# A decoder layer on one core: the mixed attention's values as 17 interleaved rows of four heads

## The chip, the cores and the metric

The kernel runs on one core of a Trainium2 chip, as one program. The metric is the device time of the whole program in microseconds (us). Three runs of the kernel before took 3079.54, 3080.31 and 3084.54 us; the median is 3080.31.

## The reference, cut to what matters

The layer takes x (8 sequences of 512 tokens, 256 wide) and a context (8 sequences of 1601 tokens, 128 wide), all float32. It adds three parts to x, each behind a layer norm: a latent attention of 16 heads, a mixed attention, and a mixture of 7 experts. The change is in the mixed attention alone:

```python
q, k, v = heads(x @ Wq + bq), heads(x @ Wk + bk), heads(x @ Wv + bv)      # 16 heads of 16
y = softmax(causal(q @ k.T / 4)) @ v                                      # 512 queries, 512 keys
qc, kc, vc = heads(x @ Wcq + bcq), heads(ctx @ Wck + bck), heads(ctx @ Wcv + bcv)
y = y + softmax(qc @ kc.T / 4) @ vc                                       # 512 queries, 1601 keys
return y @ Wp + bp
```

Each softmax is divided by its sum of exponentials. The kernel gets that sum from the same matmul that weighs the values: beside a head's 16 values of a token it keeps columns of ones, and the product with the ones is the sum.

## The kernel before, in words

The layer is a row of stages, each a block of its own with one instruction stream for each engine; a stage begins when every engine has ended the one before. The stages are `prepare`, `latent_stage`, `latent_attention`, `cross_stage`, `mixed_attention`, `route_stage` and `expert_stage`. They hand their data on through DRAM. The order of work within a stage is written out by hand, and the engines wait for each other by semaphores.

**cross_stage** (from L814) loops over the 8 batches. A batch is 27 jobs on TensorE (PE), each into one of four slots of the PSUM tile `pJ`: 4 that transpose the context, 8 that make the context's keys, 7 that make the context's values (`cval`, two tiles of 128 tokens each, 13 tiles in all, the last one of 65 tokens), 6 for the tokens' queries, keys and cross queries (`split`), 2 for the tokens' values (`val`, two tiles each). A job may start when the job four places ahead of it has been read from its slot (`freed`). The output projection of the latent attention (`c_pO`) is put behind the first job. The layer norm of the tokens is cut into four parts between DVE's jobs (`NORM_AT`); the last part comes behind the first `cval` job. PE transposes the normed tokens (L165) inside the job with number 17 (`TURN_AT`), the sixth `cval` job, behind its matmuls; ACT copies the result, and the `split` jobs need the copy. The first job of a batch waits for all value adds of the batch before.

DVE writes the values: for each tile one add of the PSUM slot and the bias row into the SBUF tile `vx` (L1005), 256 elements a partition. `vx` has, for each of 17 tiles (4 of tokens, 13 of context) and each of 16 heads, 16 values and 16 ones. The ones are set once, by POOL, ahead of everything (L924); DVE and SP wait for that. SP stores `vx` to the DRAM tensor `v1`, for each group of four heads (a quad) on its own: when the context values are there, 8 DMAs (L898, L899), and when the token values are there, 4 (L908). SP issues its DMAs in the order of the program: loads for the next batch, keys, context values, splits, token values. DVE waits for a batch's stores of values before it overwrites `vx`. At the end of the stage SP waits for all stores (L920).

**mixed_attention** (from L1075) takes 32 steps, one for each batch and quad. A step has 17 chunks of keys, 4 of the tokens and 13 of the context. For a chunk PE makes the transposed scores of four heads (L1451), ACT the exponentials `prob` (L1363), and one chunk later PE multiplies the values with them (L1469): `v` is the stationary operand, 32 columns a head, `prob` the moving one, up to 512 columns, and each of the four heads writes its own 32 partitions of the PSUM tile `pY`. Of each 32, 16 are the weighed values and 16 the same sum of exponentials. Between these, PE makes the scores a second time in the other orientation for the next step, and DVE takes their maxima (L1284 to L1309). When the 4 token chunks are done, and again when the 13 context chunks are, ACT copies `pY`, PE transposes the copy, and DVE divides by the sum, which it reads from column 16 of 32 (L1319 to L1329). SP loads the operands two steps ahead, the values last (`load_v`, L1212 and L1213); its first load of the stage waits for the memset of the tile `ks` that DVE does first (L1272).

Of the kernel before, what the change touches and what calls it, by code (L numbers as in the profile page):

```python
# [5 lines left out]
F32 = mybir.dt.float32  # L6
# [807 lines left out]
def cross_stage(nc, g, i):  # L814


    with ExitStack() as ctx:
# [12 lines left out]
        vx = r.sb("c_vx", [P, CH, H1, 2 * HW], F32)  # L830
# [39 lines left out]
        def _(sp):  # L870
# [10 lines left out]
            def batch(b, follow):  # L881
# [14 lines left out]
                for q in range(QUADS):  # L896
                    view = g["v1"][b * QUADS + q].rearrange("p c (h n) -> p c h n", h=4)
                    sp.dma_start(view[:, TT:CH - 1], vx[:, TT:CH - 1, 4 * q:4 * q + 4, :]).then_inc(cvals_out, 16)  # L898
                    sp.dma_start(view[0:LAST, CH - 1], vx[0:LAST, CH - 1, 4 * q:4 * q + 4, :]).then_inc(cvals_out, 16)  # L899
# [6 lines left out]
                for q in range(QUADS):  # L906
                    view = g["v1"][b * QUADS + q].rearrange("p c (h n) -> p c h n", h=4)
                    sp.dma_start(view[:, 0:TT], vx[:, 0:TT, 4 * q:4 * q + 4, :]).then_inc(vals_out, 16)  # L908
# [8 lines left out]
            sp.wait_ge(cvals_out, B * 32 * QUADS)  # L917
            for t in range(3):
                sp.wait_ge(splits_out[t], B * 32)
            sp.wait_ge(vals_out, B * 16 * QUADS)  # L920

        @block.gpsimd
        def _(pool):
            nc.gpsimd.memset(vx[:, :, :, HW:2 * HW], 1.0).then_inc(ones_set, 1)  # L924
# [32 lines left out]
        def _(dve):  # L957
            dve.wait_ge(ones_set, 1)
            def batch(b):
# [20 lines left out]
                for n, job in enumerate(jobs):  # L980
# [13 lines left out]
                    if job[0] in ("cval", "val"):  # L994
                        if job[1] == 0:
                            done, each = (cvals_out, 32) if job[0] == "cval" else (vals_out, 16)
                            at_least(dve, done, b * each * QUADS)
                        at_least(dve, job_done, b * NJ + n + 1)
                        for a in range(2):
                            tile = 2 * job[1] + a  # L1000
                            if job[0] == "cval" and tile >= CT:
# [4 lines left out]
                                vx[0:rows, at, :, 0:HW], pJ[0:rows, n % 4, a * D:(a + 1) * D].rearrange("p (h n) -> p h n", h=H1),  # L1006
                                g["bias_row"][0:rows, row, :].rearrange("p (h n) -> p h n", h=H1), ALU.add)
# [67 lines left out]
def mixed_attention(nc, g):  # L1075
# [5 lines left out]
    with ExitStack() as ctx:  # L1081
# [8 lines left out]
        v = [r.sb(f"d_v_{k}", [P, CH, 4 * 2 * HW], F32) for k in range(K)]  # L1090
# [101 lines left out]
        def _(sp):  # L1192
# [17 lines left out]
            def load_v(it):  # L1210
                k = it % K
                sp.dma_start(v[k][:, 0:CH - 1, :], g["v1"][it][:, 0:CH - 1]).then_inc(in_v[k], 16)  # L1212
                sp.dma_start(v[k][0:LAST, CH - 1, :], g["v1"][it][0:LAST, CH - 1]).then_inc(in_v[k], 16)  # L1213
# [10 lines left out]
            for n in range(2):  # L1224
                sp.wait_ge(ks_set, n + 1)
# [4 lines left out]
            sp.wait_ge(ks_set, K)  # L1230
# [39 lines left out]
        def _(dve):  # L1270
            for k in range(K):
# [4 lines left out]
            def read(number):  # L1276
# [25 lines left out]
                elif kind == "tail":  # L1302
# [4 lines left out]
                    if number == last_of["cross", at]:  # L1307
                        dve.wait_ge(job_read, reads[number] + 1)
                        nc.vector.tensor_reduce(negm[k][:, SELF:2 * SELF], part[k][:, :, :], AX.X, ALU.min).then_inc(comb, 1)  # L1309
                        if at == 0:  # L1310
                            dve.wait_ge(comb, 1)
                            nc.vector.memset(part[0][:, :, NB - 1:NB], FAR).then_inc(ks_set, 1)
                            dve.wait_ge(ks_set, K + K)
# [684 lines left out]
```

## Time and profile before

| | |
|---|---|
| median of three runs | 3080.31 us |
| the profiled execution's own time | 3079.45 us |
| its span, from the first to the last instruction | 3077.7 us |
| mean granted clock of PE, as a share of full speed | 0.939 |
| busy: PE, DVE, ACT, POOL | 2764.8, 2132.1, 1565.5, 674.4 us |
| the value adds (L1005) | 136, from 792.8 to 1140.7 us |
| the value matmuls (L1469) | 4352 records, 545.8 us, from 1211.9 to 2653.6 us |
| DMA traffic | 389.27 MB, a mean of 126 GB/s |

PE is TensorE and PEld its weight loads; DVE is VectorE, ACT ScalarE, POOL GpSimd, SP SyncE, which here only issues DMAs. L1005 is line 1005 of the kernel. A float32 matmul of full precision is two records, one for each of its two passes. `cross_stage` runs from about 753 to 1154 us, `mixed_attention` from there to about 2657 us. A row of a timeline may merge instructions of the same kind that follow each other; its count stands behind the x, and its length is from the start of the first to the end of the last. In brackets stands how long the engine had been idle and what ended that.

### The profile page before, as it was taken

The numbers are of one execution on the slowest core, as the hardware profiler recorded it, in microseconds if no ns is written. First come the engines' busy times: TensorE is split into PE (matmuls) and PEld (weight loads), VectorE is DVE, ScalarE is ACT, GpSimd is POOL, SyncE is SP. The second block draws the span as 40 slices with busy tenths as digits, with TensorE's granted clock in tenths as the row PEclk, the third lists the DMA queues.
The fourth block names the chain that finished last, engine by engine and source line by source line (L and its number), as shares of the span: only waits on it lengthen the run. The fifth ranks groups of instructions, "written<-read, shape, count | busy, mean of one in ns | idle before, by whom it ended". The sixth has DMA issues, their size and how long they took to land. (4 is left out here: it accounts for less than half of the span.)

```text
span 3077.7 us, 49548 instructions
## 1 busy us (share of the span) xinstructions
PE 2764.8 (90%) x17954; PEld 1617.1 (53%) x17954; DVE 2132.1 (69%) x5062; ACT 1565.5 (51%) x2101; POOL 674.4 (22%) x729
## 2 busy tenths in 40 slices
PE   6979999997898878999999999999999999753497
PEld 5755555554665644444444444444444444343487
DVE  5758888885435436778878878888888888266453
ACT  1423333332222221777777777777777778410232
POOL 0017777776000001000000000000000000033322
PEclk8989999998999995999999999999999999865799
DMA  5874445543798886243343344244334432221253
GB/s 199 301 235 131 134 131 136 136 131 107 236 318 298 294 286 127 59 96 73 71 96 77 70 93 91 67 83 96 73 71 96 82 72 41 79 79 44 62 124 64
DMA packets 276612, 389.27 MB, mean 126 GB/s; under 512 B 50605, under 2 KB 166667, under 8 KB 272176
## 3 DMA queue, kind: packets, MB, share of 16 engines
q1 hardware_dynamic: 258544, 358.11, 43.4%
q0 software_dynamic: 8640, 11.58, 1.8%
q10 hardware_dynamic: 9216, 16.78, 1.5%
q8 instruction: 131, 2.15, 0.3%
q14 instruction: 81, 0.66, 0.1%
HBM read 225.33 MB, written 164.86 MB: 127 GB/s over the span
## 5 line engine op out<-in xcount | busy, mean ns | idle before, releaser
L1363 ACT ACTIVATE d_prob<-d_pS 128x1024 f32<-128x1024 f32 (+4 forms) x1088 | 1002.4, 953 | 395.9 <-PE d_pS L1451 210.0
L1294 DVE TENSOR_REDUCE d_part<-d_pM 128x1 f32<-128x512 f32 x1040 | 674.3, 686 | 70.1 <-PE d_pM L1422 47.9
L1469 PE MATMUL d_pY<-d_prob,d_v 128*32 128x512 f32 (+4 forms) x4352 | 545.8, 574 | 0.6 <-ACT d_prob L1363 0.6
L1451 PE MATMUL d_pS<-d_qc,d_kc 49*128 49x512 f32 (+1 forms) x1664 | 536.9, 458 | 8.3 <-ACT d_prob L1363 8.3
L1422 PE MATMUL d_pM<-d_kc,d_qc 48*128 48x512 f32 x1288 | 524.0, 467 | 11.0 <-DMA d_kc<-c1h 4.2
L708 ACT ACTIVATE b_prob<-b_pS 128x1024 f32<-128x1024 f32 (+3 forms) x256 | 180.1, 704 | 346.2 <-PE b_pS L761 346.2
L1422 PEld LDWEIGHTS d_pM<-d_kc,d_qc 48*128 48x128 f32 x1288 | 232.6, 191 | 215.3 <-DVE d_part L1294 139.8
L675 DVE RECIPROCAL b_rec<-b_pY 128x128 f32<-128x128 f32 x256 | 243.1, 952 | 50.0 <-PE b_pY L780 50.0
L1451 PEld LDWEIGHTS d_pS<-d_qc,d_kc 49*128 49x128 f32 (+1 forms) x1664 | 247.6, 183 | 40.2 <-ACT d_prob L1363 29.4
L655 DVE CUSTOM_DVE_ANT_0 b_masked<-b_pM,b_future 128x128 f32<-128x128 f32 (+3 forms) x512 | 220.9, 460 | 23.4 <-PE b_pM L742 17.5
L1263 POOL TENSOR_TENSOR d_z<-d_z,d_mean 128x256 f32<-128x256 f32 x32 | 23.4, 731 | 862.4 <-DVEq L1329 862.4
L1300 DVE CUSTOM_DVE_ANT_0 d_larger<-d_pM,d_rise 128x512 f32<-128x512 f32 x248 | 171.6, 692 | 44.5 <-DVE d_part L1294 32.9
L760 PE MATMUL b_pS<-b_q,b_k 128*128 128x512 f32 (+3 forms) x512 | 195.2, 382 | 0.0
L771 PE MATMUL b_pY<-b_prob,b_v 128*64 128x512 f32 (+3 forms) x1024 | 194.2, 458 | 0.7 <-POOL b_prob L611 0.7
L1289 DVE TENSOR_REDUCE d_negm<-d_pM 128x1 f32<-128x384 f32 (+1 forms) x256 | 153.7, 622 | 46.1 <-PE d_pM L1409 32.8
L1254 POOL TENSOR_TENSOR d_kd<-d_kc 128x1024 fp32r<-128x1024 f32 x31 | 73.6, 2374 | 508.3 <-DMA d_kc<-c1h 508.3
L760 PEld LDWEIGHTS b_pS<-b_q,b_k 128*128 128x128 f32 x512 | 97.3, 190 | 157.2 <-ACT b_prob L708 89.6
L761 PE MATMUL b_pS<-b_q,b_k 97*128 97x512 f32 (+3 forms) x512 | 167.7, 328 | 0.0
L611 POOL TENSOR_SCALAR_AFFINE_SELECT b_prob<-b_prob 128x256 f32<-128x256 f32 x256 | 104.2, 407 | 274.8 <-ACT b_prob L708 274.8
L1469 PEld LDWEIGHTS d_pY<-d_prob,d_v 128*32 128x32 f32 (+1 forms) x4352 | 86.2, 108 | 138.6 <-issue 109.3
L1356 ACT ACTIVATE d_rise<-d_pM 128x512 f32<-128x512 f32 x248 | 148.6, 599 | 0.2 <-PE d_pM L1416 0.2
L622 POOL TENSOR_TENSOR b_acc<-b_acc,b_prob 128x512 f32<-128x512 f32 (+1 forms) x128 | 128.9, 1007 | 10.7
(260 smaller groups left out, 4811.0 us busy)
## 6 DMA issues: line engine op xcount, KB each, us to landing
b_q<-q0h SPq DMA_DIRECT2D x128, 256.0 KB, 4.3
d_v<-v SPq DMA_DIRECT2D x32, 1024.0 KB
d_kc<-c1h SPq DMA_DIRECT2D x128, 200.2 KB, 6.8
v<-c_vx SPq DMA_DIRECT2D x32, 768.0 KB
q0h<-a_qh SPq DMA_DIRECT2D x16, 1024.0 KB, 4.6
q0l<-a_ql SPq DMA_DIRECT2D x16, 1024.0 KB, 7.5
b_q<-q0l SPq DMA_DIRECT2D x64, 256.0 KB, 4.1
z<-b_z ACTq DMA_DIRECT2D x64, 256.0 KB, 2.0
```

The source lines that it names most:

```text
L655: return nc.vector.tensor_tensor_reduce(masked[:, slot, lo:hi], pM[:, slot, lo:hi], future[:, S - w:S], -1.0, FAR, ALU.add, ALU.min, out)
L675: nc.vector.reciprocal(rec[k % 2][:, part], pY[:, 1, part]).then_inc(rec_done, 1)
L708: nc.scalar.activation(prob[k % 2][:, j, :, P * j:S], pS[:, j % 2, :, P * j:S], ACT.Exp, scale=HD ** -0.5).then_inc(exp_done, 1)
L760: nc.tensor.matmul(out, k1[b][:, P * j:P * (j + 1)], q1[k][:, h, P * j:S], start=True, stop=False)
L761: last = nc.tensor.matmul(out, k2[b][:, P * j:P * (j + 1)], q2[k][:, h, P * j:S], start=False, stop=True)
L771: last = nc.tensor.matmul(pY[h * LD:(h + 1) * LD, 0, P * j:S], v[keys(it)][:, j, :], prob[k % 2][:, j, h, P * j:S], start=j == 0, stop=j = ...
L1294: nc.vector.tensor_reduce(part[k][:, c, n:n + 1], pM[:, slot, :], AX.X, ALU.max, negate=True).then_inc(job_read, 1)
L1300: nc.vector.tensor_tensor_reduce(larger[:, :], pM[:, slot, :], rise[:, x % RISES, :], -1.0, FAR, ALU.add, ALU.min, part[k][:, c, 1:2]).the ...
L1363: nc.scalar.activation(prob[0:n, prob_slot(it, c), 2 * j:2 * j + 2, lo:S], pS[0:n, j, :, lo:S], ACT.Exp, scale=HW ** -0.5).then_inc(exp_do ...
L1422: nc.tensor.matmul(pM[:, slot, :], qc[k][half(a, PARTS), j, t * P:(t + 1) * P], kc[k][half(a, PARTS), j, n * S:(n + 1) * S], start=True, s ...
L1451: last = nc.tensor.matmul(pS[0:n, j, a, lo:S], keys[k][half(a, PARTS + 1), j, b * P:b * P + n], qry[k][half(a, PARTS + 1), j, lo:S], start ...
L1469: last = nc.tensor.matmul(pY[32 * h:32 * h + 32, lo:S], v[k][0:n, c, 32 * h:32 * h + 32], prob[0:n, prob_slot(it, c), h, lo:S], start=j == ...
```

## The change

The values are kept in another layout, with one row of ones in place of 16. For a tile of 128 tokens and a quad of heads there were 4 x (16 values + 16 ones) = 128 words a partition; now there are 17 x 4 = 68: for each of the 16 places in a head the values of the four heads side by side, then four ones. `vx` has the quad as its outer dimension, so that a quad's tiles follow each other without gaps; with that the stores of the four quads become one DMA each (3 a batch in place of 12), with runs of 12 x 272 = 3264 bytes for the context and 4 x 272 = 1088 bytes for the tokens in place of 512. `v1` has 17 x 68 words a partition in place of 17 x 128.

The value add writes 64 consecutive words for each quad, and reads both its inputs in the order quad, place, head, the heads 16 words apart. The value matmul takes 17 columns that are 4 words apart as its stationary operand, in place of 32 consecutive ones, and writes 17 of a head's 32 partitions of `pY`. ACT still copies, and PE still transposes, all 128 partitions of `pY`; so that the rest of them holds numbers, DVE sets `pY` to 0 once, as its first instruction of the stage, and the counts that SP and DVE wait for on that semaphore go up by one.

```diff
-        vx = r.sb("c_vx", [P, CH, H1, 2 * HW], F32)
+        vx = r.sb("c_vx", [P, QUADS, CH, HW + 1, 4], F32)
...
-                for q in range(QUADS):
-                    view = g["v1"][b * QUADS + q].rearrange("p c (h n) -> p c h n", h=4)
-                    sp.dma_start(view[:, TT:CH - 1], vx[:, TT:CH - 1, 4 * q:4 * q + 4, :]).then_inc(cvals_out, 16)
-                    sp.dma_start(view[0:LAST, CH - 1], vx[0:LAST, CH - 1, 4 * q:4 * q + 4, :]).then_inc(cvals_out, 16)
+                view = g["v1"][bass.ds(b * QUADS, QUADS)].rearrange("q p n -> p q n")
+                wide = 4 * (HW + 1)
+                sp.dma_start(view[:, :, TT * wide:(CH - 1) * wide],
+                             vx[:, :, TT:CH - 1, :, :].rearrange("p q c n h -> p q (c n h)")).then_inc(cvals_out, 16)
+                sp.dma_start(view[0:LAST, :, (CH - 1) * wide:CH * wide],
+                             vx[0:LAST, :, CH - 1, :, :].rearrange("p q n h -> p q (n h)")).then_inc(cvals_out, 16)
...
-                for q in range(QUADS):
-                    view = g["v1"][b * QUADS + q].rearrange("p c (h n) -> p c h n", h=4)
-                    sp.dma_start(view[:, 0:TT], vx[:, 0:TT, 4 * q:4 * q + 4, :]).then_inc(vals_out, 16)
+                sp.dma_start(view[:, :, 0:TT * wide], vx[:, :, 0:TT, :, :].rearrange("p q c n h -> p q (c n h)")).then_inc(vals_out, 16)
...
-            nc.gpsimd.memset(vx[:, :, :, HW:2 * HW], 1.0).then_inc(ones_set, 1)
+            nc.gpsimd.memset(vx[:, :, :, HW, :], 1.0).then_inc(ones_set, 1)
...
-                                vx[0:rows, at, :, 0:HW], pJ[0:rows, n % 4, a * D:(a + 1) * D].rearrange("p (h n) -> p h n", h=H1),
-                                g["bias_row"][0:rows, row, :].rearrange("p (h n) -> p h n", h=H1), ALU.add)
+                                vx[0:rows, :, at, 0:HW, :], pJ[0:rows, n % 4, a * D:(a + 1) * D].rearrange("p (q h n) -> p q n h", q=QUADS, h=4),
+                                g["bias_row"][0:rows, row, :].rearrange("p (q h n) -> p q n h", q=QUADS, h=4), ALU.add)
...
-        v = [r.sb(f"d_v_{k}", [P, CH, 4 * 2 * HW], F32) for k in range(K)]
+        v = [r.sb(f"d_v_{k}", [P, CH, HW + 1, 4], F32) for k in range(K)]
...
-                sp.dma_start(v[k][:, 0:CH - 1, :], g["v1"][it][:, 0:CH - 1]).then_inc(in_v[k], 16)
-                sp.dma_start(v[k][0:LAST, CH - 1, :], g["v1"][it][0:LAST, CH - 1]).then_inc(in_v[k], 16)
+                head = (CH - 1) * 4 * (HW + 1)
+                flat = v[k][:, :, :, :].rearrange("p c n h -> p (c n h)")
+                sp.dma_start(flat[:, 0:head], g["v1"][it][:, 0:head]).then_inc(in_v[k], 16)
+                sp.dma_start(flat[0:LAST, head:], g["v1"][it][0:LAST, head:]).then_inc(in_v[k], 16)
...
+            nc.vector.memset(pY[:, :], 0.0).then_inc(ks_set, 1)
             for k in range(K):
                 nc.vector.memset(ks[k][:, :, :].bitcast(F32), 1.0).then_inc(ks_set, 1)
...
-                    last = nc.tensor.matmul(pY[32 * h:32 * h + 32, lo:S], v[k][0:n, c, 32 * h:32 * h + 32],
+                    last = nc.tensor.matmul(pY[32 * h:32 * h + HW + 1, lo:S], v[k][0:n, c, :, h],
                                             prob[0:n, prob_slot(it, c), h, lo:S], start=j == 0, stop=c in (TT - 1, CH - 1))
```

Left out are the counts that go with it: those of the waits on `cvals_out` and `vals_out` (32 and 16 a batch in place of 128 and 64), those of the waits on `ks_set` (one more), and the size of `v1`.

## Rows read from the trace of the kernel before

**Rows 1.** The page's second part: PE's busy tenths in 40 slices of the span

```profile
PE   6979999997898878999999999999999999753497
```

**Rows 2.** Windows (busy us and count by engine, clock, DMA share, GB/s), cross_stage

```profile
900.00:950.00 50.00, 45.31 (x176) 31.11 (x176) 23.70 (x59) 12.92 (x23) 0.00 (x0) 1.00 0.93 306
```

**Rows 3.** The windows, a stretch of mixed_attention

```profile
2000.00:2600.00 600.00, 594.42 (x4664) 287.32 (x4661) 484.72 (x947) 469.20 (x588) 47.65 (x39) 1.00 0.37 79
```

**Rows 4.** Waits in cross_stage: who waited for whom, total us, times, longest

```profile
DVE c_x L968 <- PE c_pO L1036: 134.5, 8, 32.5
...
PE d_pM L1395 <- DMA d_ks<-s1h: 22.8, 1, 22.8
...
PE c_pJ L1061 <- ACT c_xnT L939: 6.0, 8, 0.8
PE c_pJ L1028 <- DVE c_vx L1005: 5.9, 7, 0.8
```

**Rows 5.** Timeline (start, length in us, engine, line, count), end of cross_stage

```profile
1140.40 0.76 DVE L1005 TENSOR_TENSOR c_vx<-c_pJ,bias_row 128x256 f32<-128x256 f32 x2 [0.97 <-PE c_pJ L1068]
...
1146.55 4.86 SPq L908 DMA_DIRECT2D v<-c_vx  x4
...
1154.88 0.91 DVE L1272 MEMSET d_ks<- 128x1024 f32 x1 [13.72 <-PEq L817]
```

**Rows 6.** The waits of SP's queue, cross_stage

```profile
SPq L920 <- DMA v<-c_vx: 2.5, 1, 2.5
```

**Rows 7.** Groups by form (count, busy us, mean ns, idle before), DVE and POOL

```profile
L1005 DVE TENSOR_TENSOR c_vx<-c_pJ,bias_row 128x256 f32<-128x256 f32 x128 | 45.3, 419 | 9.8 <-PE c_pJ L1068 9.8
...
L431 DVE TENSOR_TENSOR a_ql<-a_pQ,a_qh 128x512 fp32r<-128x512 f32 x64 | 42.8, 689 | 23.0 <-ACT a_qh L456 20.7 <-DVE mv_a L112 0.9
...
L1324 DVE TENSOR_TENSOR d_z<-d_pM,d_rec 128x256 f32<-128x256 f32 x32 | 13.6, 424 | 1.1
...
L924 POOL MEMSET c_vx<- 128x4352 f32 x1 | 3.7, 3724 | 2.6 <-POOLq L502 2.6
```

**Rows 8.** Timeline of one batch of cross_stage, DVE and PE

```profile
933.20 0.74 DVE L1005 TENSOR_TENSOR c_vx<-c_pJ,bias_row 128x256 f32<-128x256 f32 x2
933.86 1.38 DVE L131 TENSOR_SCALAR c_xn<-c_x,mv_c,rstd_c 128x256 f32<-128x256 f32 x4
...
936.99 1.04 PE L165 MATMUL c_pT<-ident,c_xn 128*128 128x128 f32 x8
...
939.21 1.13 PE L1061 MATMUL c_pJ<-c_xnT,xWq 128*128 128x512 f32 x2 [0.74 <-ACT c_xnT L939]
...
954.07 0.66 PE L1028 MATMUL c_pJ<-ident,c_ctx 128*128 128x128 f32 x4 [0.85 <-DVE c_vx L1005]
```

**Rows 9.** The windows, two stretches of the end of cross_stage

```profile
1127.00:1138.00 11.00, 11.00 (x30) 5.38 (x29) 4.09 (x6) 4.12 (x6) 0.00 (x0) 1.00 0.97 300
1142.00:1147.00 5.00, 0.00 (x0) 0.00 (x0) 0.00 (x0) 0.00 (x0) 0.00 (x0) 0.55 1.02 381
```

**Rows 10.** DMA issues by line (count, KB of each), cross_stage

```profile
v<-c_vx SPq DMA_DIRECT2D x32, 768.0 KB
```

**Rows 11.** Timeline of PE, short windows: strips of 32, of 64, full width

```profile
2001.51 0.64 PE L1469 MATMUL d_pY<-d_prob,d_v 128*32 128x512 f32 x4
...
2001.96 0.61 PE L1469 MATMUL d_pY<-d_prob,d_v 128*32 128x512 f32 x4
...
399.90 1.08 PE L771 MATMUL b_pY<-b_prob,b_v 128*64 128x512 f32 x4
...
400.38 0.60 PE L771 MATMUL b_pY<-b_prob,b_v 128*64 128x512 f32 x2
...
939.74 1.88 PE L1061 MATMUL c_pJ<-c_xnT,xWq 128*128 128x512 f32 x4
```

**Rows 12.** Groups of weight loads (count, busy us, mean ns, idle before)

```profile
L1469 PEld LDWEIGHTS d_pY<-d_prob,d_v 128*32 128x32 f32 (+1 forms) x4352 | 86.2, 108 | 138.6 <-issue 109.3
...
L1049 PEld LDWEIGHTS c_pJ<-xWcv,c_ctxT 128*128 128x128 f32 x192 | 35.8, 190 | 23.2 <-DVE c_cl L992 18.6
```

More of the change, by code:

```diff
@@ L916, in _ @@
             sp.wait_ge(keys_out, B * 64)
-            sp.wait_ge(cvals_out, B * 32 * QUADS)
+            sp.wait_ge(cvals_out, B * 32)
             for t in range(3):
                 sp.wait_ge(splits_out[t], B * 32)
-            sp.wait_ge(vals_out, B * 16 * QUADS)
+            sp.wait_ge(vals_out, B * 16)
         @block.gpsimd
         def _(pool):
-            nc.gpsimd.memset(vx[:, :, :, HW:2 * HW], 1.0).then_inc(ones_set, 1)
+            nc.gpsimd.memset(vx[:, :, :, HW, :], 1.0).then_inc(ones_set, 1)
         @block.scalar
@@ L996, in batch @@
                             done, each = (cvals_out, 32) if job[0] == "cval" else (vals_out, 16)
-                            at_least(dve, done, b * each * QUADS)
+                            at_least(dve, done, b * each)
                         at_least(dve, job_done, b * NJ + n + 1)
@@ L1224, in _ @@
             for n in range(2):
-                sp.wait_ge(ks_set, n + 1)
+                sp.wait_ge(ks_set, 1 + n + 1)
                 load_self(n)
@@ L1229, in _ @@
                 load_v(n)
-            sp.wait_ge(ks_set, K)
+            sp.wait_ge(ks_set, 1 + K)
             sp.wait_ge(kc_set, K)
@@ L1312, in read @@
                             nc.vector.memset(part[0][:, :, NB - 1:NB], FAR).then_inc(ks_set, 1)
-                            dve.wait_ge(ks_set, K + K)
+                            dve.wait_ge(ks_set, 1 + K + K)
                 elif kind == "turn":
@@ L1935, in decoder_layer @@
             "c1h": dram("c1h", [B * QUADS, 4 * HW, SCP], F32), "c1l": dram("c1l", [B * QUADS, 4 * HW, SCP], F32),
-            "v1": dram("v1", [B * QUADS, P, CH, 4 * 2 * HW], F32), "z1": dram("z1", [B * QUADS, P, TT * 4 * HW], F32),
+            "v1": dram("v1", [B * QUADS, P, CH * 4 * (HW + 1)], F32), "z1": dram("z1", [B * QUADS, P, TT * 4 * HW], F32),
             "slot_rows": dram("slot_rows", [SLOTS, ROW], F32),
```

## The prediction

> **What bounds the kernel now.** I read the slices of the page first: PE stands at 9 in nearly all of the stretch of mixed_attention and at 8 or 9 in that of cross_stage, the two stages that the change touches [rows 1]. Then busy time by stretch. In cross_stage PE is busy 45.31 of 50 us, at a granted clock of 1.00, with DVE at 23.70 and the DMA engines at a share of 0.93 [rows 2]; in mixed_attention it is busy 594.42 of 600 us, beside DVE 484.72, ACT 469.20 and DMA 0.37 [rows 3]. Both are held by PE. The waits tell what PE's few gaps in cross_stage hang on: ACT's copy of the turned tokens (6.0 us in 8 waits) and the last value add of the batch before (5.9 us in 7); no DMA is among them after the first batch [rows 4]. The DMA engines are nearly full there, but PE does not wait for them. One place is different: after the last batch only SP and the DMA engines are at work [rows 5, 6].
>
> So the 47% of the values' bytes that go (68 words in place of 128 for one tile and four heads) save time only at the end of cross_stage. Elsewhere the change counts by what it does to DVE's adds and to PE's weight loads.
>
> **The value adds (L1005).** There are 136, 17 a batch, 419 ns each [rows 7]. Count, elements and order stay; the reads change. Both inputs are now read across the four heads, each element 64 bytes from the one before, and the result is written contiguously. No row has such a read of this length. The nearest is L1324, also 256 elements, which reads runs of 16 with gaps between: 424 ns, so gaps between runs are free. The upper end is 689 ns, a tensor_tensor of 512 elements (L431), that is each element at the price of two [rows 7]. The change per add, d, lies between 0 and +0.27 us. I take +0.27: no two elements that follow each other are neighbours in memory, and that holds of no row with the low price.
>
> The Trainium skill (page "Vector Engine (DVE) Microarchitecture Reference", section 5.2) has a VectorE port at full rate only for runs of two or more adjacent words, and 1.75 to 2.5 ns per column where both sources hop at every element, against 1.05. By it d would be 0.18 to 0.37 us, and the term below 8 to 16 us. The row of 424 ns, whose runs are of 16, agrees with the first half of this; no row shows the second.
>
> How much of it is on PE's path: in a batch, DVE does the two adds of the first context job at 933.20 and then, at 933.86, the last part of the norm; PE turns the tokens at 936.99, ACT copies them, and the split matmuls start at 939.21, after a gap of 0.74 us that ends on that copy [rows 8]. PE comes to the turn only when the sixth context job has its PSUM slot, which the second job's adds free. So four adds lie ahead of the turn: 4d. The other nine run beside the turn, the copy and the splits, for which DVE, busy less than half of the time, has the slack [rows 2]. Then PE's first transposes of the next batch wait 0.85 us for the last two adds [rows 8]: 2d more. So 6d = 1.6 us a batch; in seven batches +11.2 us (0 at the lower end). The eighth is in the next term.
>
> **The end of cross_stage.** SP issues in order. It comes to the last four value DMAs at 1146.55, though the last adds, begun at 1140.40, are over at 1141.16; they take 4.86 us to issue and the next stage's first DVE instruction is at 1154.88 [rows 5]. SP waits 2.5 us for the last to land [rows 6], so the stage ends at 1146.55 + 4.86 + 2.5 = 1153.9. The DMA engines are full: 300 GB/s in the stretch of the context values' stores (512-byte runs), 381 GB/s in that of the splits (2 KB runs) [rows 9]. A batch stores 12 full context tiles, 4 x 768 KB [rows 10], and 4 token tiles, a third of that: 4.2 MB in all, at 300 GB/s 14 us. Now it is 2.2 MB in runs of 3264 and 1088 bytes; at the splits' rate 5.9 us. The engines would be done 8 us sooner, at 1145.8. The other limit is the last add: 1141.16 and 1.6 us for 6d, one issue (1.2 us, a quarter of 4.86) and the 2.5 us of landing, 1146.5. So -7.4 us; between -5.2 (the bytes alone: 2.0 MB at 381 GB/s) and -9 (the last add's limit with d = 0).
>
> **PE's weight loads (L1469).** The four heads sit in four column strips and run together: four matmuls start at 2001.51, the second pass of the four at 2001.96, 0.45 us on. Where all 128 columns are in use the step is 0.43 (4 matmuls in 1.88 us, the last one's own length of 0.59 taken off, by 3), and with strips of 64 columns 0.48 (399.90 to 400.38) [rows 11]. A full-width matmul hides its load and a strip does not: about 0.02 us for 32 columns and 0.05 for 64. The loads' own durations have the same slope: 108 ns for 32 columns, 190 for 128, 0.85 ns a column [rows 12]. 17 contiguous columns would save 15 x 0.85 = 12.8 ns a pass. 4352 records [rows 12], 8 a group, are 544 groups of two passes: 1088 x 12.8 = -13.9 us, nearly all of it kept, since PE is busy 99% of the stage [rows 3].
>
> But the columns are now four words apart, and no row has such a load. If each cost two, 17 would cost as 34: 2 x 0.85 = 1.7 ns more a pass, +1.9 us. The ends are far apart and no row is nearer to one than to the other; I take the middle, -6.0 us, and keep both. The matmul itself (512 moving columns) does not change with 17 rows of output in place of 32.
>
> The Trainium skill (page "SBUF — State Buffer", section "Door 1: The DMA port swizzle") says that SBUF has lines of 16 bytes and wants two hits a line for its full rate. The new load hits each line once, so by that rule the gain is mostly gone and the term goes toward +1.9 us. No row here shows it.
>
> **The rest.** POOL's memset of 4352 elements a partition (3724 ns, [rows 7]) becomes one of 272; DVE, which waits for it, waits 32.5 us for PE behind it [rows 4], so nothing is gained. A memset of pY (512 elements) goes ahead of DVE's memset of 1024 (0.91 us, [rows 5]), and SP's first load, and PE, which waits 22.8 us for that load [rows 4], come as much later: 0 to 0.9 us, I take +0.5. PE gets no wait of its own for it; it is ordered through the loads. SP issues 3 value DMAs a batch in place of 12, which is hidden but at the end. d_v's loads halve, and no wait names them.
>
> **Sum.** +11.2 - 7.4 + 0.5 - 6.0 = -1.7 us on the profiled execution (3079.45 us; its span is 3077.7): 3077.8. The median of the three runs is 3080.31, 0.9 more: 3079. A difference under 0.2% (6 us) can't be told from none here.
>
> **The rivals.**
> 1. PE's loads don't mind the step, the adds do: 11.2 - 7.4 + 0.5 - 13.9 = -9.6, 3071 us. For it: the load's price goes by columns in all rows. Against it: all of those are contiguous.
> 2. Neither minds: -9 + 0.5 - 13.9 = -22.4, 3058 us. For it: L1324's 424 ns. Against it: that row reads in runs.
> 3. Slower, by the strip loads. The four heads' weights now lie in the same 16 bytes of each partition, where four strips used to read four ranges side by side. If a load costs three columns' time for each of the 17 (43 ns in place of 27), the term is 1088 x 16 = +17.6 us, and with the others +21.9: 3102 us. It decides once that term is over +2 us, which is a little over two columns' time a column. For it: nothing hides the strips' loads [rows 11]. Against it: 17 columns start with a credit of 15.
> 4. The adds cost nothing and the loads are at double price: -9 + 0.5 + 1.9 = -6.6, 3074 us.
>
> **How the numbers follow.** The forecast's case, in which both patterns cost something and the end of the stage pays for it, has 0.42 (3072 to 3085, the two ends of the loads short of rival 1 and of rival 3); rival 1 0.20, rival 2 0.09, rival 3 0.22, rival 4 0.07. Half of rival 3 stays under 3092. So the range is 3062 to 3092. Faster by over 0.2%: rivals 1 and 2, half of rival 4 and 0.04 of the forecast's case, 0.36. Slower: rival 3 and 0.03 of the forecast's case, 0.25. Within: 0.39.
>
> **What would show it.** L1005's mean: about 690 ns if the adds pay, 420 if not, and a cross_stage batch longer by 1.6 us or not at all. From the last add's end to the next stage's first DVE instruction: 5 to 7 us, not 13.7. The step between the two passes of L1469: 0.44 us if the loads gain, 0.45 if not, 0.47 in rival 3, and the stretch of mixed_attention by -14 to +18 us. The forecast is wrong if PE comes to wait for a DMA in cross_stage, or if the granted clock in mixed_attention moves.

## The result, and the profile after

The changed kernel takes 3071.51 us (median of 7 runs, 3067.42 to 3079.3), the kernel before beside it 3080.11 us (7 runs, 3079.07 to 3089.63). The ratio is 0.997 with a 95% interval of 0.9956 to 0.9984: faster by 0.3%, with an interval that excludes no change. Measured once more beside 26 runs of the kernel before (e9 below) the ratio is 0.9983 (0.9974 to 0.9992), 0.17%: the sign stands, the size does not to a tenth of a per cent. The forecast was 3079.0 with a range of 3062 to 3092. The range held. "Within 0.2%" was the likeliest of the three outcomes at 0.39; the first measurement is not in it, the second is.

The profiled execution took 3071.38 us, 8.1 less than before; its span is 3069.3, 8.4 less. The value adds and the strips' weight loads after, by form (count, busy us, mean ns of one, idle before), answer to [rows 7, 12]:

```profile
L1005 DVE TENSOR_TENSOR c_vx<-c_pJ,bias_row 128x256 f32<-128x256 f32 x128 | 65.6, 577 | 7.3 <-PE c_pJ L1068 7.3
...
L1472 PEld LDWEIGHTS d_pY<-d_prob,d_v 128*17 128x17 f32 x4096 | 83.2, 117 | 132.7 <-issue 108.6 <-ACT d_y L1350 11.5 <-ACT d_prob L1366 9.0
```

An add went from 419 to 577 ns, a load from 108 to 117 although it has 17 columns in place of 32. The waits of cross_stage after, beside [rows 4] (us in all, times, longest):

```profile
DVE c_x L968 <- PE c_pO L1036: 133.3, 8, 31.4
...
PE c_pJ L1028 <- DVE c_vx L1005: 8.1, 7, 1.2
...
PE c_pJ L1061 <- ACT c_xnT L939: 6.0, 8, 0.8
...
PE c_pJ L1049 <- DVE c_vx L1005: 2.4, 8, 0.3
```

PE waits longer for the last adds of a batch (5.9 to 8.1 us) and has a new wait, at L1049 for the PSUM slot that an add has yet to free. The end of cross_stage, timeline (start, length, in brackets the idle time before), beside [rows 8, 5]:

```profile
935.66 1.07 DVE L1005 TENSOR_TENSOR c_vx<-c_pJ,bias_row 128x256 f32<-128x256 f32 x2
...
1146.90 1.06 DVE L1005 TENSOR_TENSOR c_vx<-c_pJ,bias_row 128x256 f32<-128x256 f32 x2 [0.65 <-PE c_pJ L1068]
1148.05 0.37 SPq L908 DMA_DIRECT2D v<-c_vx  x1
...
1151.93 0.48 DVE L1273 MEMSET d_pY<- 128x512 f32 x1 [3.97 <-PEq L817]
1152.62 0.91 DVE L1275 MEMSET d_ks<- 128x1024 f32 x1 [0.20 <-issue]
```

SP now comes to its last issue right after the last add, at 1148.05; it used to come 5.4 us late. One issue of 0.37 us stands for four of 4.86. DVE's idle time from the last add to the next stage is 3.97 us, it was 13.72. The span's difference can be laid out in stretches, each from one instruction to another in both traces:

| stretch | before | after | difference |
|---|---|---|---|
| start of cross_stage (what lies before it is untouched) | 753.11 | 754.12 | +1.0 |
| from there to the end of the last adds | 388.05 | 393.84 | +5.8 |
| from there to DVE's next instruction | 13.72 | 3.97 | -9.8 |
| from there to the first exp of mixed_attention (the memset of pY is in it) | 53.15 | 53.91 | +0.8 |
| first step, from its first exp to the second step's | 54.23 | 46.50 | -7.7 |
| second step's first exp to the 32nd's | 1356.93 | 1357.79 | +0.9 |
| from there to the end | | | +0.6 |

An "exp" is ACT's exponential of L1363, and a step is one batch and quad of `mixed_attention`. So in this pair of traces the change's own parts give +5.8 - 9.8 + 0.8 + 0.9 = -2.3 us. The +5.8 moves by a microsecond with the pair: the same stretch takes 386.7 to 388.05 us (mean 387.3) in the ten traces of this document whose adds read and write runs of 16, and 393.8 and 394.0 in the two of the changed kernel. By these it is +6.6, and the own parts are -1.5. A batch of `cross_stage` shows it best: 46.78 us from one to the next before, 47.65 after, in both traces of each. Most of the rest of the pair's 8.4 us is the first step, in which the change's own work is worth 0.03 us. Its rows show the clock (windows: length, busy us of PE, PEld, DVE, ACT, POOL, granted clock, DMA share, GB/s). Before:

```profile
1142.00:1155.00 13.00, 0.00 (x0) 0.00 (x0) 0.12 (x1) 0.00 (x0) 0.41 (x1) 0.52 0.90 309
...
1175.00:1205.00 30.00, 28.57 (x51) 13.77 (x51) 28.12 (x48) 0.00 (x0) 2.35 (x1) 0.50 0.77 148
1205.00:1235.00 30.00, 30.00 (x167) 16.61 (x167) 16.28 (x33) 14.06 (x19) 2.36 (x1) 0.51 0.57 117
```

and after:

```profile
1147.00:1152.00 5.00, 0.00 (x0) 0.00 (x0) 1.03 (x3) 0.00 (x0) 0.25 (x1) 0.95 0.67 248
...
1175.00:1205.00 30.00, 29.64 (x65) 15.45 (x64) 29.67 (x51) 0.00 (x0) 2.36 (x1) 0.50 0.63 95
1205.00:1235.00 30.00, 29.73 (x229) 15.40 (x230) 22.45 (x44) 21.86 (x28) 2.38 (x1) 0.87 0.52 101
```

PE idles at the end of cross_stage, and the granted clock falls from 1.00 to 0.50 (1.2 GHz). In the opening, up to 1205, PE and DVE are both nearly full, DVE with 28.12 and 29.67 of 30 us, so PE's half rate is not alone in holding it; e8 and e12 below show what a higher clock gives there. In the first step it costs: at 0.51 PE gets through 167 matmuls in 30 us, at 0.87 through 229. The clock was back at 1234.7 before and at 1212.9 after.

### The profile page after: what moved, and what is told of

It reads as the page before. It is cut to its first block and busy times, and to the rows that moved or that the text cites. A ratio compares the mean times of both kernels' runs of the same rounds, so it can differ in the third digit from the quotient of the medians.

```text
span 3069.3 us, 49344 instructions
## 1 busy us (share of the span) xinstructions
PE 2761.2 (90%) x17954; PEld 1616.5 (53%) x17954; DVE 2152.5 (70%) x5063; ACT 1564.8 (51%) x2101; POOL 670.6 (22%) x729
## 5 line engine op out<-in xcount | busy, mean ns | idle before, releaser
L1297 DVE TENSOR_REDUCE d_part<-d_pM 128x1 f32<-128x512 f32 x1040 | 673.4, 685 | 66.9 <-PE d_pM L1425 46.5
L1472 PE MATMUL d_pY<-d_prob,d_v 128*17 128x512 f32 (+4 forms) x4352 | 544.1, 572 | 0.6 <-ACT d_prob L1366 0.6
L1472 PEld LDWEIGHTS d_pY<-d_prob,d_v 128*17 128x17 f32 (+1 forms) x4352 | 88.4, 117 | 137.4 <-issue 108.6
```

Of the source, the lines that this page charges most:

```text
L1297: nc.vector.tensor_reduce(part[k][:, c, n:n + 1], pM[:, slot, :], AX.X, ALU.max, negate=True).then_inc(job_read, 1)
L1472: last = nc.tensor.matmul(pY[32 * h:32 * h + HW + 1, lo:S], v[k][0:n, c, :, h], prob[0:n, prob_slot(it, c), h, lo:S], start=j == 0, stop=c ...
```

## The experiments

Each ran beside the kernel before. They ran on two chips (e5, e6, e7 and e9 on one, the others on another; for the first seven runs of before and after it is not on record), so a ratio to the runs beside it is safer than a difference of two rows. Two theories stood against each other from the start: A, the change's own parts are worth a few us and the moment at which the clock comes back is a matter of each run; B, the kernel fixes that moment. "Clock back" is the end of the last half-rate stretch that begins before the first step is over; "drops" are later half-rate stretches of 6.8 us in mixed_attention up to 2600; "step" is the median distance from one step's first exp to the next. All four are worked out from the trace's records, the mean granted clock is over all runs of the row. In e4, e7, e9 and e10 the clock had been back once before, 6.8 us earlier than the last drop began: from 1207.1, 1217.4, 1214.2 and 1211.8.

| kernel | us (runs) | ratio, 95% | clock back | first step | drops | step | mean clock |
|---|---|---|---|---|---|---|---|
| before | 3077.7 (105) | | 1234.7 | 54.2 | 2 | 45.019 | 0.939 |
| e1 before again | 3080.64 (12) | 1.0012, 0.9997-1.0028 | 1239.7 | 58.0 | 0 | 45.025 | 0.938 |
| e2 memset | 3077.74 (12) | 0.9993, 0.9977-1.0009 | 1235.0 | 53.8 | 3 | 45.019 | 0.940 |
| e3 merged stores | 3074.00 (12) | 0.9987, 0.9973-1.0002 | 1237.4 | 57.5 | 1 | 45.020 | 0.941 |
| e5 narrow pass | 3067.30 (9) | 0.9964, 0.9947-0.9981 | 1212.5 | 46.6 | 1 | 44.827 | 0.941 |
| e7 32 columns in hops | 3096.56 (6) | 1.0064, 1.0050-1.0078 | 1231.1 | 50.1 | 2 | 45.435 | 0.939 |
| after | 3071.51 (7) | 0.9970, 0.9956-0.9984 | 1212.9 | 46.5 | 2 | 45.048 | 0.942 |
| e9 after again | 3072.43 (12) | 0.9983, 0.9974-0.9992 | 1227.8 | 49.8 | 0 | 45.042 | 0.942 |
| e6 add writes in hops | 3072.08 (12) | 0.9983, 0.9968-0.9997 | 1224.9 | 53.5 | 2 | 45.040 | 0.942 |
| e4 side by side | 3068.23 (12) | 0.9960, 0.9943-0.9978 | 1220.7 | 49.5 | 4 | 44.818 | 0.939 |
| e13 e4 again | 3064.91 (10) | 0.9955, 0.9936-0.9973 | 1233.8 | 57.1 | 2 | 44.823 | 0.940 |
| e8 e4 and idle work | 3064.13 (12) | 0.9960, 0.9940-0.9980 | 1207.0 | 46.6 | 1 | 44.811 | 0.942 |
| e12 more of it | 3068.21 (12) | 0.9973, 0.9962-0.9984 | 1233.9 | 57.0 | 0 | 44.817 | 0.942 |
| e10 before and idle work | 3073.39 (12) | 0.9994, 0.9978-1.0009 | 1225.5 | 49.9 | 3 | 45.000 | 0.942 |

**e1 and e2: the kernel before, and before with the memset.** e2 is

```diff
+            nc.vector.memset(pY[:, :], 0.0).then_inc(ks_set, 1)
             for k in range(K):
                 nc.vector.memset(ks[k][:, :, :].bitcast(F32), 1.0).then_inc(ks_set, 1)
```

with the counts of ks_set one higher.

> The kernel before, unchanged, for a second trace and its granted clocks. Theory A: of the change's 8.6 us, some 3 are its own work and the rest is the clock of the first step of mixed_attention, which rose to full rate at 1212.9 us after the change and at 1234.7 before; if that moment is chance, it lies anywhere between 1210 and 1240 here, and the runs spread by 5 us or more beside 3080. Rival B: the moment is fixed by the kernel; then it is at 1234.7 again within one step of 3.4 us, and most runs are at 3079 to 3080.

> The kernel before with only the memset of pY put ahead of the memset of ks, and the counts on that semaphore raised by one. Theory A: +0.7 us of work on the path to the first load (0.48 us and its gap), 3081, unless the clock's moment falls otherwise. Rival B: the shift of the opening by 0.7 us is itself what moves the clock's rise; then this kernel has the rise 20 us sooner and is at 3073.

Both are the kernel before as far as the time can tell. The moment of the clock, 1239.7 and 1235.0, speaks against both versions of theory B: in e1 it is 5 us later than in the first trace of the same kernel, and shifting the opening by 0.7 us (e2) did not bring it forward by 20. What counts is the spread: the 35 runs of before beside these went from 3064.11 to 3093.37 us, where the first three had lain within 5 us. Their granted clock goes with it: the three runs at 0.944 took 3064.11, 3066.93 and 3069.89 us, the two at 0.934 3091.74 and 3093.37. A line through the 117 runs of before whose clock is on record has a slope of 2.5 us per 0.001 of mean clock. e2's memset begins 13.64 us after the last add and the next one 0.69 us later, as after the change.

**e3: the stores alone.** All 128 words stay, in the order quads, tiles, heads, words, so that one issue stores four quads.

```diff
-                for q in range(QUADS):
-                    view = g["v1"][b * QUADS + q].rearrange("p c (h n) -> p c h n", h=4)
-                    sp.dma_start(view[:, 0:TT], vx[:, 0:TT, 4 * q:4 * q + 4, :]).then_inc(vals_out, 16)
+                sp.dma_start(view[:, :, 0:TT * wide], vx[:, :, 0:TT, :, :].rearrange("p q c h n -> p q (c h n)")).then_inc(vals_out, 16)
```

> The kernel before with only the stores of the values merged: vx with the quads outside, 3 stores a batch in place of 12, runs of 6144 and 2048 bytes, but still 128 words for a tile and quad, and the old matmul. Theory A: adds stay at 420 ns, the batch period at 46.78 us; at the end of cross_stage the same bytes go at the higher rate of long runs (4.2 MB at 381 GB/s in place of 300: 3 us less), so the distance from the last add to the first instruction of mixed_attention is 10 to 11 us in place of 13.7, in all 3077. Rival: the end is bound by SP's issues (4.86 us for the last four); then merging alone brings it to about 6 us, and all to 3073.

Its timeline at the end of cross_stage:

```profile
1140.48 0.76 DVE L1005 TENSOR_TENSOR c_vx<-c_pJ,bias_row 128x256 f32<-128x256 f32 x2 [0.97 <-PE c_pJ L1068]
1141.32 0.37 SPq L908 DMA_DIRECT2D v<-c_vx  x1
1150.77 0.91 DVE L1272 MEMSET d_ks<- 128x1024 f32 x1 [9.54 <-PEq L817]
```

The issue is no longer late, and the idle time falls from 13.72 to 9.54 us. The bytes are all still there, and from 1142 to 1147 the engines move 389 GB/s:

```profile
1142.00:1147.00 5.00, 0.00 (x0) 0.00 (x0) 0.00 (x0) 0.00 (x0) 0.00 (x0) 0.82 1.04 389
```

So merged stores are worth 4.2 us of the tail and halving the bytes the next 4.8 (e4, with the same 17 words and adds that cost nothing more, has 4.77 us of idle time). The 4.2 us lie between the two answers of the expectation and have two possible causes that e3 does not part: fewer issues, and longer runs. From 1127 to 1138 us, in the stretch of the context values' stores, the engines moved 390 GB/s in e3 and 300 before [rows 9].

**e4 and e13: 17 words of a head side by side.** This is the changed kernel with another order of the same 68 words: four heads, 17 words each. The bytes, the stores and the memset are those of the change; the adds read runs of 16 and the loads read neighbours.

```diff
-        vx = r.sb("c_vx", [P, QUADS, CH, HW + 1, 4], F32)
+        vx = r.sb("c_vx", [P, QUADS, CH, 4, HW + 1], F32)
...
-                    last = nc.tensor.matmul(pY[32 * h:32 * h + HW + 1, lo:S], v[k][0:n, c, :, h],
+                    last = nc.tensor.matmul(pY[32 * h:32 * h + HW + 1, lo:S], v[k][0:n, c, h, :],
```

> The change with the other order within a quad: 17 words a head side by side, the heads one after the other; same bytes, same stores, same memset. The add reads and writes runs of 16, the matmul's 17 columns are contiguous. Theory A: the adds are back from 577 to 424 ns and the batch period from 47.65 to 46.8 us (7 us in 8 batches); a load of 17 neighbouring columns takes 95 ns in place of 117 and the step between the two passes 0.44 in place of 0.456, 1088 x 14 ns = 15 us less in mixed_attention: 3050 at a like clock. Rival: the loads are not what holds the strips (the step has a floor of about 26 ns over the columns' 427), then only the adds come back: 3065.

> The kernel of e4 once more. By the time at equal granted clock it is 13 to 14 us ahead of the changed kernel, but its mean clock over 12 runs was 0.9390, where the changed kernel's was 0.9423 over 19. If that is a property of the kernel (shorter passes let the clock drop more often inside mixed_attention, 6.8 us at a time): mean clock 0.938 to 0.940, two or more such drops in the profile, 3066 to 3070 us. If it was the luck of the runs: mean clock 0.941 to 0.943, at most two drops, 3057 to 3064 us.

Groups by form in e4, then the end of its cross_stage in the timeline:

```profile
L1472 PEld LDWEIGHTS d_pY<-d_prob,d_v 128*17 128x17 f32 x4096 | 68.0, 95 | 133.9 <-issue 107.8 <-ACT d_y L1350 11.6 <-ACT d_prob L1366 11.0
...
L1005 DVE TENSOR_TENSOR c_vx<-c_pJ,bias_row 128x256 f32<-128x256 f32 x128 | 45.2, 416 | 9.8 <-PE c_pJ L1068 9.8
```

```profile
1141.06 0.76 DVE L1005 TENSOR_TENSOR c_vx<-c_pJ,bias_row 128x256 f32<-128x256 f32 x2 [0.97 <-PE c_pJ L1068]
...
1146.58 0.48 DVE L1273 MEMSET d_pY<- 128x512 f32 x1 [4.77 <-PEq L817]
```

The adds are back at 416 ns, the loads at 95. From the start of cross_stage (754.65) to the start of the last pair of adds are 386.4 us, after the change 392.8: the adds' hops cost 6.4 us there, and 0.3 more in the last pair. A step takes 44.82 us in place of 45.04: 0.23 x 32 = 7.2 us. The expectation had twice that, since it counted a load's price 1088 times; e5 shows why it is 544. With 0.8 us of tail to be given back, 13 us are to be had over the changed kernel. Over 22 runs of this kernel and 19 of the changed one the means are 3066.0 and 3072.6 us: 6.6 us came. The mean granted clock says where the others are, 0.9396 against 0.9423. That 0.0027 is 16 us more at half rate, which at the slope above is the missing 6 to 7 us. My expectation of e13 asked whether this was luck; 0.940 and two drops lie between its two answers. The two kernels never ran beside each other; against the runs of before beside each, the changed kernel's clock (e9) is 0.0026 up, e4's 0.0002 down and e13's 0.0009 up. Why this order gets less clock stays open.

**e5: the narrow pass alone.** Layout, adds and transfers as before, with the memset of pY as in e2; each pass takes the first 17 of a head's 32 columns.

```diff
-                    last = nc.tensor.matmul(pY[32 * h:32 * h + 32, lo:S], v[k][0:n, c, 32 * h:32 * h + 32],
+                    last = nc.tensor.matmul(pY[32 * h:32 * h + HW + 1, lo:S], v[k][0:n, c, 32 * h:32 * h + HW + 1],
```

> The kernel before with the clearing of d_pY (0.48 us), where each pass of the values takes only the first 17 of a head's 32 columns, which lie side by side; layout, adds and transfers are as before, so this is the loads' part alone. Both theories: the distance from pass to pass falls from 453 to 441 ns (15 columns less at 0.8 ns), a load from 108 to 95 ns, the L1005 add stays at 417-419 ns. Theory A (the moment at which the clock comes back after cross_stage is a matter of each run, and what a shorter pass gives is about half of itself): 3071 to 3078 us, a step of mixed_attention at 44.8 us where it was 45.02, the clock back anywhere in 1205 to 1240. Theory B (the narrower passes themselves bring the clock back earlier): back before 1222 as in the two kernels with 17 columns, and 3066 to 3072 us.

**e7: 32 columns in hops.** The interleaved order with all 32 rows: `vx` and `v` are `[..., 2 * HW, 4]`, and the pass writes 32 rows of pY.

> The interleaved order with all 32 rows kept (16 values, 16 ones), so a pass loads 32 columns that lie 16 bytes apart; bytes as before the change. If a column in hops costs twice one side by side (1.7 ns against 0.85): pass to pass 427 + 54 = 481 ns, a step of mixed_attention about 45.5 to 46.1 us, time 3088 to 3115 us. If a column costs the same in hops and the changed kernel's 456 ns has another cause: 453 to 458 ns and 3076 to 3084 us.

With these two the price of a column can be read. Loads by form, in e5 and then in e7:

```profile
L1470 PEld LDWEIGHTS d_pY<-d_prob,d_v 128*17 128x17 f32 x4096 | 68.3, 95 | 132.4 <-issue 108.9 <-ACT d_y L1348 11.6 <-ACT d_prob L1364 8.3
```

```profile
L1472 PEld LDWEIGHTS d_pY<-d_prob,d_v 128*32 128x32 f32 x4096 | 110.5, 146 | 133.0 <-issue 107.9 <-ACT d_y L1350 11.6 <-ACT d_prob L1366 9.9
```

Side by side 32 columns take 108 ns and 17 take 95: 0.87 ns a column. In hops of 16 bytes 32 take 146 and 17 take 117: 1.93 ns. The distance between the starts of a group's two passes (medians of some 400 groups between 1300 and 2600 us) has the same slopes: 453 and 441 ns side by side, 0.8 a column, 483 and 456 in hops, 1.8. A group is the eight records of one chunk, four heads and two passes. One row shows it for a whole group, e7 above and e5 below:

```profile
2003.06 1.09 PE L1472 MATMUL d_pY<-d_prob,d_v 128*32 128x512 f32 x8
```

```profile
2003.42 1.05 PE L1470 MATMUL d_pY<-d_prob,d_v 128*17 128x512 f32 x8
```

But the distance from a group's first pass to PE's next operation falls by the same 12 ns (996 to 984), not by 24. And from PE's operation before a group to its first pass it is 397 ns in e2, 401 in e5 and 401 in e7, which does not follow the load's 108, 95 and 146 ns. The load of a group's first pass is hidden and only that of the second is exposed. So the price of a load counts 544 times and not 1088, and 544 x 12 ns = 6.5 us; e5's step is 0.19 us shorter than e2's, x 32 = 6.1 us. e5's median is 10 us below e2's; of the other 4 the clock explains 1.5 (0.9407 against 0.9401 over the runs, at 2.5 us per 0.001), and the rest lies within the two intervals (e2 and e5 ran on different chips as well). The clock came back at 1212.5, as theory B had it, but the band of theory A, 1205 to 1240, holds that too. e7's 483 ns and 3096.56 us are what two columns' time for one had forecast (481 ns, 3088 to 3115 us). Its step is 0.42 us longer than e2's, x 32 = 13 us, and its 8.59 us of idle time at the end of cross_stage repeat e3's finding on the bytes.

**e6: where an add's hop lies.** The order of the walk is turned round: sources in a row, the result in hops of 4 words.

```diff
-                                vx[0:rows, :, at, 0:HW, :], pJ[...].rearrange("p (q h n) -> p q n h", q=QUADS, h=4),
+                                vx[0:rows, :, at, 0:HW, :].rearrange("p q n h -> p q h n"), pJ[...].rearrange("p (q h n) -> p q h n", q=QUADS, h=4),
...
```

> The changed kernel, with the L1005 add walking its sources in their own order and its result in hops of 4 words, in place of hopped sources and a run of 4 in the result. If the 158 ns of an add come from the two hopped reads: 416 to 440 ns. If from the hopped side whichever it is: 500 to 580 ns. If writes in hops cost more than reads: over 600. Time: theory A 3068 to 3074 us if the add falls to 420 (some 5 us of the batches come back), 3071 to 3074 if it stays.

```profile
930.50 1.07 DVE L1005 TENSOR_TENSOR c_vx<-c_pJ,bias_row 128x256 f32<-128x256 f32 x2
...
932.68 5.26 DVE L1005 TENSOR_TENSOR c_vx<-c_pJ,bias_row 128x256 f32<-128x256 f32 x11
```

and the same eleven adds after the change:

```profile
937.93 5.51 DVE L1005 TENSOR_TENSOR c_vx<-c_pJ,bias_row 128x256 f32<-128x256 f32 x11
```

The bias row is turned in the same way; `pJ[...]` is shortened. Here a mean misleads. e6's add has a record of 625 ns, longer than the 577 of the changed kernel and by the expectation's bounds the answer that writes cost more, but eleven in a row take 5.26 us and not 5.51. The records overlap; what holds up the next add is the distance between two starts (medians over the adds that follow each other), 462 ns in e6, 490 after the change and 331 before. By that the hop costs 131 ns an add in the result and 159 in the sources. From the first add in the rows here to the start of the stage's last pair e6 takes 210.8 us (930.50 to 1141.31), after the change it is 211.2, before 207.2 [rows 8, 5].

**e9: the changed kernel again.**

> The changed kernel once more, for the moment at which the clock comes back. Theory A (a matter of each run): the moment lies anywhere in 1205 to 1240, the first step of mixed_attention at 46 to 57 us with it, median 3069 to 3076. Theory B (fixed by the kernel): 1213 within 8 us and a first step of 46.5 within 2 us, median 3070 to 3073.

Same steps (45.042 us), same 3.97 us of idle time. The clock rises at 1214.2, inside theory B's band, but falls again from 1221.0 to 1227.8, and the first step takes 49.8 us, outside B's. The median, 3072.43, lies in both.

**e8, e12, e10: work for the idle PE.** While PE waits at the start of mixed_attention it multiplies the unit matrix with itself, 26 times before its first job and 12 times before the first cross job (e12: 36 and 16; e10: 26 and 12 in the kernel before). Nobody reads the products.

```diff
+            idle_work(26)
             for number in opening:
+                if number == first["cross", 0]:
+                    idle_work(12)
                 make(number)
```

> The 17 words of each head side by side (as e4), and TensorE given work that nobody reads while it waits between cross_stage and mixed_attention: 26 products of the unit matrix with itself before its first job there, 12 more before the first cross job. No result changes. If the moment at which the clock comes back follows what TensorE did just before (theory B, which the narrow passes of e5 also speak for): the half-rate stretch is shorter than e4's 1145.6 to 1220.7 by 10 us or more, the opening (first scores) comes up to 10 us earlier, first step of mixed_attention near 45 to 47 us, and 3056 to 3064 us. If the moment is chance (theory A) or set otherwise: stretch and time as e4, 3066 to 3070 us, or up to 5 us longer where the added products run at half rate and hold up the first jobs.

> The kernel before the change, with the same 26 and 12 products. Theory B: its half rate, 1142.5 to 1234.7 before, ends before 1222, and 3066 to 3073 us, so that the clock alone gives what the change gave. Theory A: ends in 1205 to 1240 as it falls out, 3076 to 3081 us.

> As e8, with 36 and 16 products in place of 26 and 12 (some 3 and 1.2 us more of TensorE's time at full rate, which fits before the first jobs at 1154.7 and 1167.7). If more work carries the clock further: half rate gone by 1200, first step of mixed_attention 44.8 to 46.6 us, 3058 to 3064 us. If e8 had taken what there was: 3062 to 3067 us. If the added products run at half rate and hold up the first jobs: 3066 to 3072.

The windows of e8:

```profile
1145.00:1175.00 30.00, 25.08 (x131) 18.63 (x131) 16.92 (x31) 0.00 (x0) 8.19 (x3) 0.74 0.78 148
1175.00:1205.00 30.00, 30.00 (x90) 15.55 (x89) 27.34 (x49) 3.67 (x4) 2.35 (x1) 0.50 0.36 60
1205.00:1235.00 30.00, 29.70 (x236) 15.12 (x233) 23.05 (x44) 23.30 (x31) 2.38 (x1) 0.97 0.50 94
```

and of e12:

```profile
1145.00:1175.00 30.00, 26.44 (x157) 20.69 (x157) 15.56 (x29) 0.00 (x0) 8.19 (x3) 0.79 0.72 144
1175.00:1205.00 30.00, 30.00 (x88) 16.07 (x91) 28.23 (x51) 3.67 (x4) 2.35 (x1) 0.50 0.36 59
1205.00:1235.00 30.00, 30.00 (x160) 14.15 (x153) 14.46 (x27) 14.34 (x20) 2.35 (x1) 0.52 0.54 98
```

The added work raises the clock while it runs (0.74 and 0.79 from 1145 to 1175; in e13, the same kernel without it, it is 0.50). Then the opening falls back to 0.50 in both, and what counts, the clock in the first step, is 0.97 in one profile and 0.52 in the other. e8's trace alone would have spoken for theory B (half rate gone at 1207.0, first step 46.6 us); e12's, with more of the same work, has 1233.9 and 57.0. Nor did the higher clock shorten the opening: from DVE's first instruction of the stage to the first exp it is 53.6 and 54.6 us in e8 and e12, 53.3 and 54.1 in e4 and e13 without the added work, where the expectation had up to 10 us less. So the mean clock rose by 0.0024 against e4 and e13, and the time did not move: 24 runs of e8 and e12 have a mean of 3066.0 us, 22 of e4 and e13 have 3066.0. A mean clock that was bought where PE alone does not end the stretch was worth nothing here. e10 is 2.4 us below the runs of before in the mean and its interval holds 1; it can't be told from no change.

**What the fourteen traces say of the clock.** e4 and e13 are one kernel, and their clock came back at 1220.7 and 1233.8; e8 and e12 differ by some 4 us of idle work and have 1207.0 and 1233.9. So the moment is not fixed by the kernel, and theory B as it was put falls. Theory A is not whole either. The profiles without idle work have first steps of 46.5, 46.6, 49.5, 49.8, 53.5 and 57.1 us where a pass is 17 columns wide (mean 50.5), and 50.1, 53.8, 54.2, 57.5 and 58.0 where it is 32 (mean 54.7). 19 runs of the changed kernel have a mean clock of 0.9423 and 117 of the kernel before 0.9393; runs of one kernel scatter by 0.002, so means over so many differ by more than chance. Some 0.002 of it is the end of cross_stage, where PE used to idle 12 us at half rate and now idles hardly any; that part is worth nothing in itself. e4 and e13 idle as little there and have 0.9396, so in them something took it back. Whether narrow passes bring the clock back sooner is suggested and not shown.

## Why the prediction was right and wrong

**What bounds it**: right. Both stages are held by PE, no transfer became a wait in cross_stage, and only what SP and the DMA engines do at its end counted.

**The value adds**: the rule for what lies on the path was right, the price was mis-sized. I took d = +0.27 us, the price of two elements for each. It is +0.159, from start to start. With six adds a batch on the path a batch would grow by 6 x 0.159 = 0.95 us; it grew by 0.87 (46.78 to 47.65). Over the stage +5.8 was measured in the pair and +6.6 over all traces, where the steps of the forecast (11.2 and 1.6 in the last batch) add up to 12.8. The row of 689 ns that I leaned on was the upper end of a bound, and I took an end where I had no row between. The Trainium skill (page "Vector Engine (DVE) Microarchitecture Reference", section 5.2) has 1.75 to 2.5 ns a column with hops on both sources against 1.05. Here the distance between starts gives 490 / 256 = 1.91 ns against 331 / 256 = 1.29. Such a distance also carries what an add costs apart from its columns, so only the increment compares: 0.62 ns a column, under the page's 0.7; the measurement decides.

**The end of cross_stage**: right in what limits it, and nearly in size. With the last batch's 1.6 us the step had -9.0 us from the last add's end on, and -9.75 was measured. The parts differ: the one issue costs 0.37 us and not a quarter of 4.86 (in e3 too, where the DMA engines are full), and the landing wait is 1.9 us in place of 2.5. The sign named for it, 5 to 7 us of idle time, did not come: it was 3.97, and the forecast's own terms (13.7 - 9.0) give 4.7.

```profile
SPq L920 <- DMA v<-c_vx: 1.9, 1, 1.9
```

**The memset of pY**: +0.5 forecast, +0.7 by the rows (0.48 us and the gap of 0.20 behind it).

**PE's weight loads**: this step failed, by two terms in it. The price a column was one of the two ends and not the middle: 1.8 to 1.9 ns in hops against 0.8 to 0.87 side by side, that is a little over two columns' time for one. And the count was 544, not 1088, because a group's first load is hidden behind what PE did before. Forecast -6.0, measured +0.9 (0.03 us a step); the end of +1.9 was twice too far for the same reason. The row that I read it from shows the distance between two passes of a group [rows 11], and I took it to hold between groups as well without reading one distance across a group's edge. The rule of 16-byte lines (the Trainium skill, page "SBUF — State Buffer", section "Door 1: The DMA port swizzle"), which wants two hits a line for the full rate, agrees with the doubled price: one hit a line costs 1.8 ns a column, four neighbours a line 0.8. No run here has two columns a line, so whether two are enough is not shown.

**The sum**: -1.7 forecast for the change's own work, -2.3 measured in the pair, with errors of -7.0 (adds), -0.75 (tail), +0.3 (memset) and +6.9 (loads) that cancel. (By the +6.6 of all traces it is -1.5, with -6.2 in place of -7.0.) The agreement is luck and no merit of the terms. Rival 1's time, 3071, is the measured one, and its mechanism is refuted: the loads do mind the hop. Rival 3's (three columns' time for one) is refuted as well, and rival 2 and 4 with the adds' 159 ns.

**What was missed**: the clock. The prediction named a move of the granted clock in mixed_attention as what would make it wrong and gave it no chance or price. In the profiled pair it is -7.7 us of -8.4; over all runs, 19 against 117, the difference of the means is 5.6 us, of which the change's own work is 1.5 to 2.3, and 3.3 to 4.1 are left. The mean clock, 0.0030 higher, of which 0.002 is idle time at the end of cross_stage, accounts for some 2.5 of them at 2.5 us per 0.001; the rest is within the spread of the means. The rows for it were there: the half rate lasts well past the opening in the trace of before, and a drop of 6.8 us in its third step makes it 48.1 us where the others are 45.0.

Of the two orders of the same 68 words the one with each head's 17 side by side is better: 0.9955 to 0.996 of the time before, with none of the cost in adds and loads.

## What to carry to other kernels

Price a changed access pattern on each engine that reads the tile, not only on the one that writes it: here one interleaving cost DVE 159 ns an add and gave back all that 15 fewer columns had saved PE. Before multiplying a saved load or wait by its count, read the distance across the group's edge too. Where a mean clock explains a difference, look in which stretch it moved; here half rate cost time where PE alone ended the stretch, and none that showed in the opening.

## What was unexpected of the hardware

- A weight load of 17 columns 16 bytes apart takes 117 ns, one of 32 neighbours 108.
- A DVE add that writes in hops has a longer record than one that reads in hops (625 and 577 ns) and lets the next one start sooner (462 and 490 ns).
- Twice the same kernel had its clock back at 1220.7 and at 1233.8 us of the span, and 105 runs of the kernel before spread over 29 us with mean clocks of 0.934 to 0.944.
- PE at work all through the opening did not bring the clock back for 30 us and more: between 1175 and 1205 it was 0.50 in every profile shown here, and even 38 or 52 added products did not hold it up past 1175.
